# Slot ids of a mixture-of-experts layer: transposition through DRAM in place of a spreading matmul, wide one-hots, and an earlier zeroing store

**Profile.** One profiled execution on the slowest core, in us unless ns is written; L12 is line 12 of the kernel. 1 busy time (PEld: TensorE's weight loads), 2 busy tenths in 40 slices (PEclk: granted clock), 3 DMA queues, 4 the chain that ended last, 5 costly groups with the idle time before them and its releaser, 6 DMA issues.

```text
span 576.7 us, 10944 instructions
## 1 busy us (share of the span) xinstructions
PE 435.5 (76%) x3630; PEld 263.1 (46%) x3630; DVE 368.7 (64%) x1457; ACT 275.0 (48%) x649; POOL 281.2 (49%) x553
## 2 busy tenths in 40 slices
PE   2465888987888988989898999888899565228840
PEld 1242434544564555646464646443343543127740
DVE  6932766799858696796869676577431268743440
ACT  2112126768737585674757565675466322012200
POOL 8154633655437667474664666547220000037882
PEclk9999999999979999998999999999799675567875
DMA  7003441343340322324141421228220310001335
GB/s 185 12 28 92 118 120 32 93 121 89 95 125 30 121 58 92 87 76 114 53 121 31 120 58 56 85 57 230 75 76 2 110 36 2 1 10 50 42 33 85
DMA packets 50791, 43.55 MB, mean 76 GB/s; under 512 B 4824, under 2 KB 45232, under 8 KB 50608
## 3 DMA queue, kind: packets, MB, share of 16 engines
q1 hardware_dynamic: 46598, 39.44, 24.2%
q0 software_dynamic: 2960, 3.15, 3.7%
q10 hardware_dynamic: 1178, 0.27, 0.2%
HBM read 25.64 MB, written 17.86 MB: 75 GB/s over the span
## 4 chain that ended last, share of the span: by engine, by line
PE 41%; DVE 27%; POOL 14%; ACT 8%; issue 7%; DMA 1%; POOLq 0%; ACTq 0%; DVEq 0%
PE pv_ps L1102 7%; DVE mx L1485 5%; PE work_ps L1167 5%; PE st_ps L1087 5%; ACT probs_all L813 4%; PE st_ps L1074 4%; DVE junk L1489 3%; POOL probs_all L701 3%; PE score_ps L1061 3%; PE work_ps L1014 2%; POOL out L711 2%; DVE ei L1620 2%; POOL odd_sum L711 2%; PE work_ps L999 2%; PE work_ps L1029 1%
## 5 line engine op out<-in xcount | busy, mean ns | idle before, releaser
L813 ACT ACTIVATE probs_all<-st_ps 128x512 f32<-128x512 f32 x256 | 143.2, 594 | 48.4 <-PE st_ps L1087 47.6
L1489 DVE CUSTOM_DVE_ANT_0 junk<-score_ps,mask 128x256 bf16<-128x256 f32 x256 | 94.4, 418 | 48.1 <-PE score_ps L1061 47.6
L1061 PE MATMUL score_ps<-stk_all 48*128 48x256 bf16 x512 | 94.0, 292 | 12.0 <-DVE mx L1485 9.8
L1485 DVE TENSOR_REDUCE mx<-score_ps 128x2 f32<-128x512 f32 x128 | 83.7, 680 | 28.0 <-PE score_ps L1061 26.9
L1087 PE MATMUL st_ps<-stk_all 51*128 51x256 bf16 x512 | 83.8, 279 | 7.9 <-ACT probs_all L813 7.1
L1102 PE MATMUL pv_ps<-probs_all,vx 128*18 128x256 f32 x1024 | 69.4, 390 | 0.0
L1087 PEld LDWEIGHTS st_ps<-stk_all 51*128 51x128 bf16 x512 | 37.2, 95 | 50.9 <-issue 27.7
L1074 PE MATMUL st_ps<-mbias,identb 128*128 128x512 bf16 x128 | 43.4, 388 | 8.4 <-ACT probs_all L813 6.2
L1061 PEld LDWEIGHTS score_ps<-stk_all 48*128 48x128 bf16 x512 | 35.3, 97 | 31.3 <-DVE mx L1485 22.8
L600 POOL TENSOR_SCALAR shift<-mv_all 128x2 f32<-128x2 f32 x40 | 9.6, 240 | 70.3 <-DVE mv_all L1364 69.8
L767 ACT ACTIVATE z_all<-x_all,shift,inv_root 128x128 f32<-128x128 f32 x64 | 27.8, 489 | 17.5 <-POOL shift L603 17.4
(11 more groups left out here) (337 smaller groups left out, 959.6 us busy)
## 6 DMA issues: line engine op xcount, KB each, us to landing
stk_all<-kscr SPq DMA_DIRECT2D x32, 192.0 KB
stk_all<-qscr SPq DMA_DIRECT2D x32, 192.0 KB
hotw<-hotscr SPq DMA_DIRECT2D x8, 512.0 KB, 4.7
kscr<-kparts SPq DMA_DIRECT2D x16, 192.0 KB, 2.1
qscr<-qparts SPq DMA_DIRECT2D x16, 192.0 KB, 2.1
kscr<-kparts SPq DMA_DIRECT2D x16, 128.0 KB, 2.1
qscr<-qparts SPq DMA_DIRECT2D x16, 128.0 KB, 2.1
ctx_in<-in_ctx SPq DMA_DIRECT2D x8, 128.0 KB, 3.3
```

The costliest lines, as they stand in the source:

```text
L813: act.activation(probs[n % 12][:, :, :], st_ps[n % 2][:, :], ACT.Exp, scale=SCALE).then_inc(exp_done, 1)
L1061: ins = mm(score_ps[n % 2][:, S * i:S * i + S], qst[k % 3][r0:r0 + MROW, t, P * qt:P * qt + P], kst[k % 3][r0:r0 + MROW, t, :], start=True ...
L1485: dve.tensor_reduce(mx[k % 2][:, qt, 2 * pair:2 * pair + 2], s2, AX.X, ALU.max).then_inc(s_maxed, 1)
L1489: ins = dve.tensor_tensor_reduce(junk[m % 2][:, i, :], s2[:, i, :], mask[:, qt, :], 1.0, -3.0e38, ALU.mult, ALU.max, mx[k % 2][:, qt, h:h ...
```

**Old kernel.**

| what | us |
|---|---|
| median of 3 runs | 573.05 |
| profiled execution | 578.47 |
| its span in the profile | 576.7 |
| main pipeline ends, last residual added | about 451 |
| threshold rounds | 466 to 495 |
| slot to ids, one-hots to ids written | 503.4 to 514.4 |
| first gather starts | 515.3 |
| odd_sum zeroing of 1 MB, issued at 426.2, issue to landing | 5.3 |
| small stores of 128 or 192 KB, issue to landing | 2.1 |
| load of W2, 1 MB, issue to landing | 11.2 |

**Task.**

```python
def _L1_ffn_ref(x, Wg, W1, W2, W3):
    capacity = n // e                                  # 2048 / 8 = 256
    scores = (x_flat @ Wg.T).T                         # 8 x 2048
    top_vals, token_idx = jax.lax.top_k(scores, capacity)
    token_w = jax.nn.softmax(top_vals, axis=-1)
    xg = x_flat[token_idx]
    h = silu(einsum('eic,ehc->eih', xg, W1)) * einsum('eic,ehc->eih', xg, W3)
    y = jnp.einsum('eih,ech->eic', h, W2) * token_w[..., None]
    out = jnp.zeros_like(x_flat).at[token_idx.reshape(-1)].add(y.reshape(-1, c))
```

**Change tried.** The one-hots are made by one VectorE operation each instead of 16, with the one-hot index innermost. GpSimd takes 9 of 16 tiles of one product instead of 5 of 16 one-hot rows. The id matmuls write all experts to partitions 0 to 15. The matmuls with the matrix `spread`, the mask and the reduction are gone, and with them the constants `tilen`, `tileb` and `spread`; the ids go to a small DRAM buffer and come back transposed. The zeroing of odd_sum reads 64 zero columns of `wg_pad` and is issued at step 216, between two weight loads.

```diff
-        TP = 5
+        TP = 9
...
                     sp.dma_start(w3n[:, :, :], a["L1_ffn_W3"].rearrange("e (t p) c -> p (e t) c", p=P)).then_inc(ld_moe, 16)
+                    sp.dma_start(odd_sum.rearrange("(p r) (h d) -> p (r h) d", p=P, h=2),
+                                 wg_pad[:, 0:64].unsqueeze(1).to_broadcast([P, 32, 64])).then_inc(rows_out, 16)
                     sp.dma_start(w2n[:, :, :], a["L1_ffn_W2"].rearrange("e c h -> c e h")).then_inc(ld_moe, 16)
-            sp.wait_ge(pool_late, 1)
-            sp.dma_start(odd_sum.rearrange("(p r two) d -> p r (two d)", p=P, two=2),
-                         zero[:, :].unsqueeze(1).to_broadcast([P, 8, S])).then_inc(rows_out, 16)
...
+            sp.wait_ge(idrows_ready, 1)
+            sp.dma_start(idscr.rearrange("e (h l) -> h e l", l=16), idrows[:, :, :]).then_inc(ids_stored, 16)
+            sp.wait_ge(ids_stored, 16)
+            sp.dma_start(ids[:, :].rearrange("p (e i) -> p e i", i=2), idscr.rearrange("e (p i) -> p e i", i=2)
+                         ).then_inc(ids_ready, 16)
...
             def constants_moe():
+                pool.iota(iota16[:, :], pattern=[[1, 16]], base=0, channel_multiplier=0,
+                          allow_small_or_imprecise_dtypes=True)
                 pool.iota(tokp[:, :], pattern=[[0, 2]], base=0, channel_multiplier=1,
                           allow_small_or_imprecise_dtypes=True)
-                step_(pool.iota(tilen[:, :].rearrange("p (c e) -> p c e", e=E), pattern=[[1, NT], [0, E]], base=0,
-                                channel_multiplier=0, allow_small_or_imprecise_dtypes=True))
-                pool.tensor_copy(tileb[:, :], tilen[:, :])
-                step_(pool.memset(spread[:, :, :, :], 0.0))
-                for j in range(4):
-                    v_ = spread[:, j, :, :].rearrange("p u (g l) -> p u g l", l=16)
-                    step_(pool.affine_select(out=v_, in_=v_, compare_op=ALU.not_equal, fill=1.0, base=-32 * j,
-                                             pattern=[[-8, 2], [-1, 8], [0, 16]], channel_multiplier=1))
+                pool.iota(tilec[:, :], pattern=[[1, NT]], base=0, channel_multiplier=0,
+                          allow_small_or_imprecise_dtypes=True)
...
-            for j in range(2):
+            for e in range(E):
                 for c in range(NT):
-                    for i in range(4):
-                        n = E * c + 4 * j + i
-                        ins = mm(st_ps[0][32 * i:32 * i + 16, 32 * j:32 * j + 32].rearrange("p (v k) -> p v k", v=2),
-                                 hot_high[:, :, n], place[:, :, :, n], start=(c == 0), stop=(c == NT - 1),
-                                 skip_group_check=True)
+                    n = E * c + e
+                    ins = mm(st_ps[0][0:16, 32 * e:32 * e + 32].rearrange("p (v k) -> p v k", v=2), hot_high[:, n, :],
+                             place[:, :, n, :], start=(c == 0), stop=(c == NT - 1))
             ins.then_inc(id_psum, 1)
-            pe.wait_ge(idrows_ready, 1)
-            for i in range(4):
-                for u in range(2):
-                    ins = mm(st_ps[1][:, 128 * i + 64 * u:128 * i + 64 * u + 64], spread[:, i, u, :],
-                             idpair[:, :, :, :], start=True, stop=True)
-            ins.then_inc(idspread_psum, 1)
...
-            for k in range(16):
-                ins = ts(hot_low[:, k, :], low_f, float(k), None, ALU.is_equal)
-            ins.then_inc(hot_low_ready, 1)
-            for k in range(16):
-                ts(hot_high[:, k, :], high_f, float(k), None, ALU.is_equal)
+            every = iota16[:, :].unsqueeze(1).to_broadcast([P, P, 16])
+            tt(hot_low, low_f.unsqueeze(2).to_broadcast([P, P, 16]), every, ALU.is_equal).then_inc(hot_low_ready, 1)
+            tt(hot_high, high_f.unsqueeze(2).to_broadcast([P, P, 16]), every, ALU.is_equal)
             dve.wait_ge(hot_low_ready, 1)
-            tt(place[:, 1, TP:16, :], hot_low[:, TP:16, :], tileb[:, :].unsqueeze(1).to_broadcast([P, 16 - TP, P]),
-               ALU.mult).then_inc(hot_tiles, 1)
-            dve.tensor_reduce(lowmask[:, :], ident[:, :].rearrange("p (j l) -> p l j", l=16), AX.X, ALU.max)
+            tt(place[:, 1, E * TP:P, :].rearrange("p (c e) k -> p c (e k)", e=E),
+               hot_low[:, E * TP:P, :].rearrange("p (c e) k -> p c (e k)", e=E),
+               tilec[:, TP:NT].unsqueeze(2).to_broadcast([P, NT - TP, E * 16]), ALU.mult).then_inc(hot_tiles, 1)
             dve.wait_ge(id_psum, 1)
-            dve.tensor_copy(idpair[:, :, :, :], st_ps[0][:, 0:64].rearrange("p (j v k) -> p j v k", j=2, v=2)
-                            ).then_inc(idrows_ready, 1)
-            dve.wait_ge(idspread_psum, 1)
-            link(tt(idspread[:, :, :], st_ps[1][:, :].rearrange("p (n l) -> p n l", l=16),
-                    lowmask[:, :].unsqueeze(1).to_broadcast([P, 32, 16]), ALU.mult))
-            link(dve.tensor_reduce(idsum[:, :, :, :].rearrange("p n j v -> p (n j v)"), idspread[:, :, :], AX.X, ALU.add))
-            stt(ids[:, :].rearrange("p (j n u) -> p n u j", j=2, u=2),
-                idsum[:, :, :, 1].rearrange("p (n u) j -> p n u j", u=2), float(P),
-                idsum[:, :, :, 0].rearrange("p (n u) j -> p n u j", u=2), ALU.mult, ALU.add).then_inc(ids_ready, 1)
+            link(dve.tensor_copy(idpair[:, :], st_ps[0][0:16, 0:32 * E]))
+            pair = idpair[:, :].rearrange("p (e v k) -> p e v k", v=2, k=16)
+            stt(idrows[:, :, :], pair[:, :, 1, :], float(P), pair[:, :, 0, :], ALU.mult, ALU.add).then_inc(idrows_ready, 1)
```

More of the change, by code:

```diff
@@ L116, in decoder @@
         iota_rev = sb("iota_rev", [P, P])
+        iota16 = sb("iota16", [P, 16])
         tokp = sb("tokp", [P, 2])
-        tilen = sb("tilen", [P, P])
-        tileb = sb("tileb", [P, P], BF16)
+        tilec = sb("tilec", [P, NT])
         digits = sb("digits", [P, 3], I32)
@@ L125, in decoder @@
         emask = sb("emask", [P, E])
-        zero = sb("zero", [P, S])
         half = sb("half", [P, 2])
@@ L241, in decoder @@
         probs_b = probs_all[:, :, :].rearrange("p a n -> p (a n)").bitcast(BF16)
-        hot_high = probs_b[:, 0:P * 16].rearrange("p (k n) -> p k n", k=16)
-        hot_low = probs_b[:, P * 16:2 * P * 16].rearrange("p (k n) -> p k n", k=16)
-        place = probs_b[:, 2 * P * 16:4 * P * 16].rearrange("p (v k n) -> p v k n", v=2, k=16)
+        hot_high = probs_b[:, 0:P * 16].rearrange("p (n k) -> p n k", k=16)
+        hot_low = probs_b[:, P * 16:2 * P * 16].rearrange("p (n k) -> p n k", k=16)
+        place = probs_b[:, 2 * P * 16:4 * P * 16].rearrange("p (v n k) -> p v n k", v=2, k=16)
         slot_i, high_i = ei[:, 0:P].bitcast(I32), t2[:, P:S].bitcast(I32)
[L246 to L252, removed]
+        high_f, low_f = t2[:, 0:P], t1[:, P:S]
+        idpair = sb("idpair", [16, 32 * E])
+        idrows = sb("idrows", [16, E, 16], I32)
         ids = sb("ids", [P, 2 * E], I32)
@@ L267, in decoder @@
         hotscr = [dram(f"hotscr{i}", (E, S), BF16) for i in range(2)]
+        idscr = dram("idscr", (E, CAP), I32)
         zrows = dram("zrows", (B * S, D), F32)
@@ L329, in decoder @@
         hot_tiles, id_psum, idrows_ready = sem("hot_tiles"), sem("id_psum"), sem("idrows_ready")
-        idspread_psum, ids_ready = sem("idspread_psum"), sem("ids_ready")
+        ids_stored, ids_ready = sem("ids_stored"), sem("ids_ready")
         ws_added = sem("ws_added")
@@ L564, in constants @@
                           allow_small_or_imprecise_dtypes=True)
-                pool.memset(zero[:, :], 0.0)
                 step_(pool.memset(halfmask[:, :], 0.5))
@@ L716, in _ @@
             pool.wait_ge(hot_low_ready, 1)
-            tt(place[:, 1, 0:TP, :], hot_low[:, 0:TP, :], tileb[:, :].unsqueeze(1).to_broadcast([P, TP, P]),
-               ALU.mult).then_inc(hot_tiles, 1)
+            tt(place[:, 1, 0:E * TP, :].rearrange("p (c e) k -> p c (e k)", e=E),
+               hot_low[:, 0:E * TP, :].rearrange("p (c e) k -> p c (e k)", e=E),
+               tilec[:, 0:TP].unsqueeze(2).to_broadcast([P, TP, E * 16]), ALU.mult).then_inc(hot_tiles, 1)
             pool.wait_ge(rows_out, 48)
-            pool.wait_ge(ids_ready, 1)
+            pool.wait_ge(ids_ready, 16)
             for e in range(AHEAD_E):
```

**After the run.** Slower: a run takes 1.1% more time than it did.

The changed kernel takes 581.37 us (median of 6 runs, 579.14 to 582.79), the kernel before 573.81 us on the same chip (6 runs). The ratio is 1.011, with a 95% interval of 1.0078 to 1.0142: slower by about 6 us (the ratio gives 6.3 us on 574; the two medians lie 7.6 us apart).

A forecast was written before the change was run, and what follows sets the result against it. The prediction took the chain of waits to bound the kernel in two places, the main loop (+1 us) and the slot ids (+6 us, all on the path): 573 + 1 + 6 = 580 us, range 574 to 588.

The forecast's parts named there:

- Dropping the constants removes up to 3.5 us of waiting: Main loop, 392 to 411 us: about 3.9 us less GpSimd work, so TensorE waits up to 3.5 us less.
- The zeroing delays the load of the row maxima: SyncE queue, main loop: 4096 pieces of 256 bytes ahead of the load add 4 to 8 us, eating the gain.
- The two parts add: Main loop, +1 us (-3.5 to +5), and slot ids at 503 to 515 us, +6 us, were summed.
- The one-hots cost about the same: Slot ids: 2 wide operations at 2 x 2.2 us against 4.7 us before in 32 narrow ones.
- The product of one-hots and tile numbers: Slot ids, ahead of the matmuls: the prediction gave it no term.
- The matmuls, 3 to 7 us in one column group: Slot ids: 128 small matmuls, 3.12 us over four column groups before, take 3 to 7 us in one.
- The round trip through DRAM: Slot ids, after the matmuls: copy and operation 0.6, store 2.0, load 3 to 4, about 6.4 us against 2.4, so +4.

**Why the prediction was right.**

The main cause of the outcome: the changed kernel is slower by 6 us (ratio 1.011) because its new id stage takes 4.4 us more (17.4 us from the cast of the slots to the first gather, against 13.0), and because the early zeroing of odd_sum costs 7.2 us in the main pipeline, where TensorE waits 4.7 us for a small load queued behind it, and so more than eats the 5.3 us that dropping GpSimd's constants gains. With the zeroing alone moved back behind the pipeline the changed kernel took 573.33 us, level with before (ratio 0.9998).

The forecast was 580 us, 573 and +7 in two parts: about +1 us in the pipeline and +6 us in the id stage. The direction, both places and the sum held; several terms were off, and they offset each other, so that the sum came out this close is partly luck.

- *Dropping the constants removes up to 3.5 us of waiting.* The mechanism held, the size was too small: when GpSimd built the constants again in the changed kernel with late zeroing, the time went from 573.33 to 578.58 us, and the pipeline took 5.3 us more. TensorE waits 3.9 us for GpSimd there. In the kernel before, the granted clock is 1.00 ahead of that wait and 0.67 in the 6.7 us behind it, so the wait costs more than its length.
- *The zeroing delays the load of the row maxima, for 4 to 8 us more in the queue.* Right in kind: a wait of 4.7 us on that load appeared, and the stretch lost 7.2 us against the same kernel with late zeroing. The sum had set some 4.5 us against the 3.5 us of gain. Again the wait is followed by the lower clock (0.54 over 8.3 us, where without the wait it was 1.00). The Trainium skill, page "TensorE: Matmul & The Clock Gate", section "HAM oscillation — how this bites in real kernels", describes such waits on a DMA that are followed by matmuls at half clock; the trace agrees, with 16 matmuls in 1.91 us behind the wait and in 1.06 us without it.
- *The two parts add.* They did only because both were made: the early zeroing alone, in the kernel before, cost nothing (ratio 0.9999, 0.996 to 1.0038), since the wait for the constants covered it. Its price appears once that wait is gone.
- *The one-hots cost about the same, 2 x 2.2 us by the rate of 512 elements in 0.69 us.* The outcome held, 4.41 us instead of 4.51, but by luck: that rate gives 2.8 us for 2048 elements, not 2.2, and the narrow ones were slow only beside GpSimd (1.72 us for the first 16 and 2.95 us for the second; in the kernel before with the early zeroing alone GpSimd gave way instead, and the second 16 took 1.73).
- *The product of one-hots and tile numbers was left out of the sum.* This is the step that failed: it holds back the matmuls by 2.1 us. VectorE took 3.00 us for its 896 elements while GpSimd worked on 1152; with GpSimd's share moved to VectorE, all 2048 took 2.28 us and the id stage was 0.7 us shorter. GpSimd's product ended at 508.07 and VectorE's at 509.02, 0.95 us later, which is what 896 elements cost alone (2.28 us x 896/2048 = 1.0). So the trace reads as if VectorE stood still until GpSimd was done. The Trainium skill, page "SBUF — State Buffer", section "Who interferes with whom", says that a VectorE instruction with two SBUF inputs contends with a GpSimd instruction that reads SBUF, through a shared port pair that is "an exclusive lock"; the trace agrees to 0.1 us. A smaller part is the new form of the product: 1.11 ns an element on VectorE alone, against 0.63 ns before (1408 in 0.88 us). At the old rate VectorE alone would need some 1.3 us for all 2048, an estimate from that row.
- *The matmuls, 3 to 7 us in one column group, with +2 us in the sum.* Off: 3.58 us, +0.5 us. They run at a granted clock of 0.50 in both kernels, at 28.0 ns for one in a single column group against 24.4 ns over four.
- *The round trip through DRAM, +4 us.* Too large: the store landed in 1.42 us and the load in 1024 pieces of 8 bytes in 2.10 us, where 2.0 and 3 to 4 us were put (the latter from no row); from the end of the matmuls to the first gather the time grew by 1.9 us.

So the id stage was forecast at +6 us and measured at +4.4, the pipeline at +1 and measured at +2.1. The stretch from the end of the pipeline to the slots, which the forecast left alone, was 0.7 us shorter. That lies in 32 matmuls ahead of the threshold rounds, which took 3.97 us at a granted clock of 0.91 instead of 4.76 us at 0.76; why the clock differs there was not tried.

**What to carry to other kernels.**

A small transfer that the next step needs should not be issued into the queue that a bulk transfer has just filled. Whether a bulk transfer does harm depends on slack that another wait may be giving it, so a change that removes a wait must be followed to what that wait was hiding. A stall of TensorE in a full stretch cost more than its length here, since the matmuls behind it ran at a lower clock: waits of 2.7, 3.9 and 4.7 us cost 3.7, 5.3 and 7.2 us. Before an elementwise product is split between VectorE and GpSimd, compare with VectorE alone: here the split took longer than one engine.

**What the runs showed of the hardware.**

- After a wait of 4.7 us in which TensorE did nothing, its granted clock was 0.54 over the following 8.3 us although it was busy for 8.01 us of them; against the kernel without the wait the stretch lost 7.2 us in all, 2.5 more than the wait.
- Zeroing 1 MB of DRAM late and alone landed in 5.3 us in pieces of 1 KB and in 7.8 us in pieces of 256 bytes, and early in the queue the smaller pieces made TensorE wait 4.7 us instead of 2.7.
- Which of VectorE and GpSimd is held up can differ between kernels with the same id stage: in the profile of the kernel before, GpSimd's product of 640 elements took 1.41 us and the 16 one-hots of VectorE beside it 2.95 us; in that kernel with the early zeroing alone the same two took 3.60 and 1.73 us. The stage took 13.0 us both times.
- The time ahead of GpSimd's constants for the last layer (step 206 of the pipeline) varied from 386.9 to 393.3 us over eight profiles, and by 5 us between two of the same kernel, while the later stretches of that kernel agreed within 0.3 us. A difference of two single profiles is to be read from landmark to landmark.
